# Attention loops turned to chunk, pair, unit, with two heads in the row halves of TensorE and the mix ahead of the scores

### What does this kernel compute?

```python
q = (x @ Wq + bq).reshape(B, N, H, hd)      # B=4, N=3136, H=8, hd=8; k and v alike
scores = jnp.einsum('bihd,bjhd->bhij', q, k) / sqrt(hd)
scores = scores + col_bias[None, :, None, :]   # one bias per head and key
attn = softmax(scores, axis=-1)
out = jnp.einsum('bhij,bjhd->bihd', attn, v).reshape(B, N, D)
return out @ Wo + bo
```

### What was edited?

- Attention now loops over 28 chunks of queries (all images), in each over 4 pairs of heads, and in each pair over 24 units of one key tile. A unit is one score tile for each of the two heads; q and k rows of a head fill 64 rows (six products of the bf16 parts instead of nine, plus bias and shift), head 0 in rows 0 to 63 and head 1 in rows 64 to 127 of the array.
- The exponential of a unit is still 128x896. The tails of both heads are one matmul and one exponential of 128x448.
- A round is two units. TensorE issues the mix of round r (four matmuls, two tiles by two heads, in the four column groups), and behind it the scores of units 2r+3 and 2r+4.
- The token stage stores q and k in this row layout, with 12 stores per chunk instead of 2. The projection phase is gone: each chunk's sums are stored, loaded back, normalised and projected during the next chunk.

```diff
-BIAS_ROW = 9 * HD
+HROWS = 64
+Q_PARTS = (0, 0, 0, 1, 1, 2)
+K_PARTS = (0, 1, 2, 0, 1, 0)
+BIAS_ROW = len(Q_PARTS) * HD
...
-                    for i in range(2):
-                        sp.dma_start(k.d_qk[:, i, b * C:b * C + C, bass.ds(c * CH, CH)].rearrange("j r n -> r j n"),
-                                     part[i * C:i * C + C]).then_inc(stored, 16)
+                    for i, (d_rows, parts) in enumerate(((k.d_q, Q_PARTS), (k.d_k, K_PARTS))):
+                        for s, a in enumerate(parts):
+                            sp.dma_start(d_rows[b * H:b * H + H, s * HD:s * HD + HD, bass.ds(c * CH, CH)],
+                                         part[i * C:i * C + C, a, :]).then_inc(stored, 16)
...
+    ITERS = B * NCH
+    UNITS = KT - 1
     AHEAD = 3
     RING = 6
+    ROUNDS = UNITS // 2
+    TAIL_EXP_AT, TAIL_MIX_AT = 2, 4
+    PROJECT_PAIR, PROJECT_AT = 1, 6
...
+                def scores(it, p, u):
+
+                    if u == 0:
+                        pe.wait_ge(q_in[p], it * 16 + 16)
+                    pe.wait_ge(e_rdy, it * PER_IT + p * UNITS + u + 1)
+                    for h in range(2):
+                        at = slice(h * HROWS, h * HROWS + HROWS)
+                        m = mm(p_sc[u % AHEAD][:, h, 0:CH], kst[p][at, u * P:u * P + P], qst[p][at, :],
+                               start=True, stop=True)
                     m.then_inc(s_rdy, 1)
...
+                def tail_scores(it, p):
+                    pe.wait_ge(te_rdy, it * PAIRS + p + 1)
+                    mm(p_side[:, 0:CH], kst[p][:, (KT - 1) * P:NP], qst[p][:], start=True, stop=True).then_inc(t_rdy, 1)
+
+                def mix(it, p, r):
+                    if r == 0:
+                        pe.wait_ge(mx_out, it * PAIRS + p + 1)
+                    pe.wait_ge(e_rdy, it * PER_IT + p * UNITS + 2 * r + 2 + AHEAD)
+                    for g in range(2):
+                        t = 2 * r + g
+                        for h in range(2):
+                            o32 = 64 * h + 32 * g
+                            m = mm(p_mx[o32:o32 + HD + 1, 0:CH], vst[p][:, h, t, :], probs[:, t % RING, h, :],
+                                   start=(r == 0), stop=(r == ROUNDS - 1))
                     m.then_inc(used, 1)
...
+                def project(it):
+                    pe.wait_ge(o_rdy, it + 2)
+                    for j in range(4):
+                        m = mm(p_side[0:TM, j * C:j * C + C], o[:, j * TM:j * TM + TM], k.wo[:], start=True, stop=True)
+                    m.then_inc(y_sum, 1)
+
+                def iteration(it, first, last):
+                    for p in range(PAIRS):
+                        if not first and p == PROJECT_PAIR + 1:
+                            pe.wait_ge(y_rdy, it)
+                        tail_scores(it, p)
+                        for r in range(ROUNDS):
+                            mix(it, p, r)
+                            if r == TAIL_MIX_AT:
+                                tail_mix(it, p)
+                            for u in (2 * r + AHEAD, 2 * r + AHEAD + 1):
+                                if u < UNITS:
+                                    scores(it, p, u)
+                                elif p + 1 < PAIRS:
+                                    scores(it, p + 1, u - UNITS)
+                                elif not last:
+                                    scores(it + 1, 0, u - UNITS)
+                            if not first and p == PROJECT_PAIR and r == PROJECT_AT:
+                                project(it - 1)
...
+                with act.Fori(0, ITERS) as it:
+                    for p in range(PAIRS):
+                        for u in range(UNITS):
+                            act.wait_ge(s_rdy, it * PER_IT + p * UNITS + u + 1)
+                            if u % 2 == 0:
+                                act.wait_ge(used, it * R_PER_IT + p * ROUNDS + u // 2 + 1)
+                            a(probs[:, u % RING], p_sc[u % AHEAD][:, :, 0:CH], ACT.Exp).then_inc(e_rdy, 1)
+                            if u == TAIL_EXP_AT:
+                                act.wait_ge(t_rdy, it * PAIRS + p + 1)
+                                act.wait_ge(t_used, it * PAIRS + p + 1)
+                                a(ptail[:], p_side[:, 0:CH], ACT.Exp).then_inc(te_rdy, 1)
...
+                with dve.Fori(1, ITERS) as it:
+                    iteration(it, False)
+                normalise(ITERS - 1)
+                add_residual(ITERS - 1)
```

More of the change, by code:

```diff
@@ L89, in __init__ @@
         self.bo = keep("attn_bo", [TM, C], F32)
-        self.wo = keep("attn_wo", [P, C], F32)
+        self.wo = keep("attn_wo", [C, C], F32)
         self.ident = keep("ident", [P, P], F32)
@@ L96, in __init__ @@
         self.flag = keep("need_maximum", [1, 1], I32)
[L98 to L104, removed]
+        self.d_q = scratch("q_rows", [B * H, HROWS, NP], BF16)
+        self.d_k = scratch("k_rows", [B * H, HROWS, N], BF16)
+        self.d_mx = scratch("mixed_rows", [PAIRS, P, CH], F32)
 def setup_phase(k):
@@ L199, in _ @@
                 load(k.bo[:], io["L0_attn_bo"].partition_broadcast(TM))
-                for half in range(2):
-                    load(k.wo[half * C:half * C + C, :], io["L0_attn_Wo"])
+                load(k.wo[:], io["L0_attn_Wo"])
                 load(k.ident[:], io["c_ident"])
-                sp.wait_ge(zeroed, 1)
-                for bh in range(B * H):
-                    sp.dma_start(k.d_shift[bh], zero[:]).then_inc(written, 16)
+                sp.dma_start(k.d_q[:, BIAS_ROW:HROWS, :],
+                             io["c_q_rows"].unsqueeze(0).to_broadcast([B * H, HROWS - BIAS_ROW, NP])).then_inc(written, 16)
+                sp.dma_start(k.d_k[:, SHIFT_ROW:HROWS, :],
+                             io["c_k_rows"].unsqueeze(0).to_broadcast([B * H, HROWS - SHIFT_ROW, N])).then_inc(written, 16)
                 sp.wait_ge(rowed, 1)
                 for b in range(B):
-                    sp.dma_start(k.d_bias[b * H:b * H + H].rearrange("h a n -> (h a) n"), rows[:]).then_inc(written, 16)
-                sp.wait_ge(written, 16 * (B * H + B))
+                    sp.dma_start(k.d_k[b * H:b * H + H, BIAS_ROW:SHIFT_ROW, :], rows[:, 0:N]).then_inc(written, 16)
+                sp.wait_ge(written, 16 * (2 + B))
             @block.gpsimd
             def _(pool):
-                nc.gpsimd.memset(zero[:], 0.0).then_inc(zeroed, 1)
                 pool.wait_ge(indexed, 1)
@@ L622, in _ @@
                 v.memset(k.values[:, :, 0:KT - 1, HD], 1.0).then_inc(ones, 1)
-                v.memset(k.values[0:TAIL, :, KT - 1, HD], 1.0).then_inc(ones, 1)
+                for i in range(2):
+                    v.memset(k.values[i * TAIL:i * TAIL + TAIL, i::2, KT - 1, HD], 1.0).then_inc(ones, 1)
                 def take_products(it):
@@ L670, in _ @@
                         n = min(8, KT - 8 * g)
[L671 to L675, removed]
+                        if n == 8:
+                            v.tensor_tensor(k.values[:, b * H:b * H + H, 8 * g:8 * g + n, 0:HD],
+                                            p_v[g % 2][:, 0:n * C].rearrange("p (t h d) -> p h t d", h=H, d=HD),
+                                            k.bv[:].rearrange("p (h d) -> p h d", d=HD).unsqueeze(2).to_broadcast(
+                                                [P, H, n, HD]), ALU.add).then_inc(v_rdy, 1)
+                            continue
+                        for i in range(2):
+                            at = slice(i * TAIL, i * TAIL + TAIL)
+                            v.tensor_tensor(k.values[at, b * H + i:b * H + H:2, KT - 1, 0:HD],
+                                            p_v[g % 2][at, 0:C].rearrange("p (h d) -> p h d", d=HD)[:, i::2, :],
+                                            k.bv[at, :].rearrange("p (h d) -> p h d", d=HD)[:, i::2, :],
+                                            ALU.add).then_inc(v_rdy, 1)
                 take_products(LAST - 1)
@@ L689, in _ @@
                 dve.wait_ge(flagged, 1)
[L692 to L737, removed]
 def maximum_phase(k):
@@ L885, in attention_phase @@
+    SPARE = RING // 2
+    PER_IT = PAIRS * UNITS
+    R_PER_IT = PAIRS * ROUNDS
+    TAIL_EXP_AT, TAIL_MIX_AT = 2, 4
+    PROJECT_PAIR, PROJECT_AT = 1, 6
+    assert UNITS % AHEAD == 0 and UNITS % RING == 0
     with ExitStack() as ctx:
@@ L914, in attention_phase @@
         mx_out = sem("mixed_taken")
-        stored = [sem(f"mixed_stored{i}") for i in range(2)]
-        tail_clean = sem("tail_slot_zeroed")
+        mx_stored = [sem(f"mixed_stored{p}") for p in range(PAIRS)]
         sums_clean = sem("sums_bank_zeroed")
+        carrier = sem("wait_carrier_sp")
+        num_in = sem("numerators_in")
+        step_sem = sem("normalise_step")
+        o_rdy = sem("attn_out_ready")
+        y_sum = sem("projected")
+        y_rdy = sem("residual_added")
         with nc.Block() as block:
@@ L921, in _ @@
             def _(pool):
-                nc.gpsimd.memset(ptail[:], 0.0).then_inc(tail_clean, 1)
```

(194 more changed lines are left out.)

242 lines of the change are left out of this document (55 added, 187 removed).

### What did one profiled run look like?

How to read it: one execution, slowest core, us unless ns; L and a number is a source line. 1 busy time by engine, 2 the same in 40 slices (tenths; PEclk the granted TensorE clock), 3 DMA queues, 4 the chain that set the end, 5 groups by cost and what they waited for, 6 DMA issues and landing times. The chain is left out here.

```text
span 4143.9 us, 70513 instructions
## 1 busy us (share of the span) xinstructions
PE 3763.9 (91%) x22028; PEld 1078.4 (26%) x22028; DVE 964.0 (23%) x2112; ACT 2934.5 (71%) x3851; POOL 202.0 (5%) x280
## 2 busy tenths in 40 slices
PE   0799969999999999999999999999994258999998
PEld 0244412222222222222222222222222242333332
DVE  5454400000000000000000000000012685555555
ACT  0343369999999999999999999999992123555554
POOL 2100000000000000000000000000001120000101
PEclk9788889999999999999999999999996558999999
DMA  1211100000100000010000000000105300000000
GB/s 17 48 44 38 27 23 18 23 13 13 25 16 13 16 24 13 13 23 17 13 16 25 13 13 22 18 13 14 37 5 106 80 0 2 5 6 4 4 4 7
DMA packets 55562, 86.42 MB, mean 21 GB/s; under 512 B 24028, under 2 KB 48748, under 8 KB 53864
## 3 DMA queue, kind: packets, MB, share of 16 engines
q1 hardware_dynamic: 54728, 85.95, 9.1%
q0 software_dynamic: 800, 0.04, 0.1%
HBM read 57.04 MB, written 28.93 MB: 21 GB/s over the span
## 5 line engine op out<-in xcount | busy, mean ns | idle before, releaser
L1050 ACT ACTIVATE probs<-p_scores 128x896 f32<-128x896 f32 x2688 | 2319.4, 915 | 231.9 <-PE p_scores L971 227.4
L971 PE MATMUL p_scores<-stage_q,stage_k 128*128 (+1 forms) x5376 | 1288.3, 355 | 28.6 <-DMA stage_q<-shift_parts 28.6
L987 PE MATMUL p_mixed<-probs,stage_v 128*9 128x448 f32 x10752 | 1262.5, 541 | 0.1
L971 PEld LDWEIGHTS p_scores<-stage_q,stage_k 128*128 128x128 bf16 x5376 | 416.0, 98 | 1264.0 <-ACT probs L1050 840.9
L1068 DVE COPY mixed<-p_mixed 128x448 f32 x224 | 139.9, 625 | 2454.5 <-PE p_mixed L987 2454.5
L1711 ACT ACTIVATE hidden_relu<-p_hid,expert_b 128x448 f32<-128x448 f32 x448 | 284.2, 634 | 313.8 <-PE p_hid L1639 302.5
L1770 DVE TENSOR_TENSOR hidden_gated<-p_gb,hidden_relu 128x448 f32<-128x448 f32 x448 | 278.8, 623 | 328.9 <-ACT hidden_relu L1711 259.3
L987 PEld LDWEIGHTS p_mixed<-probs,stage_v 128*9 128x9 f32 x10752 | 159.4, 88 | 498.7 <-ACT probs L1050 332.3
L1639 PE MATMUL p_hid<-x_hi_mid,expert_w_parts 128*128 (+1 forms) x896 | 249.7, 361 | 0.0
L1657 PE MATMUL p_out<-hidden_gated,expert_w 128*64 128x448 f32 x896 | 219.4, 568 | 0.2 <-DVE hidden_gated L1770 0.2
L993 PE MATMUL p_mixed<-probs_tail,stage_v 128*9 128x448 f32 x448 | 206.1, 542 | 0.0
(11 more groups left out here) (202 smaller groups left out, 1848.8 us busy)
## 6 DMA issues: line engine op xcount, KB each, us to landing
stage_q<-qk_parts SPq DMA_DIRECT2D x96, 147.0 KB
stage_k<-qk_parts SPq DMA_DIRECT2D x96, 147.0 KB
mixed<-mixed SPq DMA_DIRECT2D x128, 98.0 KB
numerators<-mixed SPq DMA_DIRECT2D x28, 448.0 KB
qk_parts<-qk_parts_chunk SPq DMA_DIRECT2D x56, 168.0 KB, 2.7
image<-in_x SPq DMA_DIRECT2D x8, 784.0 KB, 8.0
recips<-denominator_recips SPq DMA_DIRECT2D x28, 112.0 KB
out<-y_token_major SPq DMA_DIRECT2D x28, 112.0 KB, 2.0
```

The costliest lines, as they stand in the source:

```text
L971: m = mm(p_sc[u % AHEAD][:, j, 0:CH], stage.kk[i][:, t * P:t * P + P], stage.q[i][:, bass.ds(c * CH, CH)], start=True, stop=True)
L987: m = mm(p_mx[32 * j:32 * j + HD + 1, 0:CH], vst[i][:, t, :], probs[:, t % (RING * UNIT), :], start=(g == 0), stop=(g == BATCHES - 1))
L1050: a(probs[:, at:at + UNIT, :], p_sc[u % AHEAD][:, :, 0:CH], ACT.Exp).then_inc(e_rdy, 1)
```

### How fast was the old version?

| what | value |
|---|---|
| time, median of 3 runs | 4139.23 us (4138.13 to 4141.64) |
| span of the profiled execution | 4143.9 us |
| PE busy | 3763.9 us (91%) |
| ACT busy | 2934.5 us (71%) |
| DVE busy | 964.0 us (23%) |
| DMA moved | 86.42 MB, 55562 packets |
| granted clock, 0 to 700 us | 0.87 |
| granted clock, 700 to 3200 us | 0.99 |
| PE busy, 3200 to 3350 us | 47.03 us of 150 |

### What was predicted before the run?

The prediction took attention to be bound by a chain through TensorE and ScalarE, 2.37 us per round of two units; 4139 + 693 (attention) - 114 (projection) + 20 (stores) = 4738 us, predicted 4740 us, range 4600 to 5080.

### What happened to the run time?

The kernel now needs 12.4% more time.

The changed kernel took 4650.74 us, median of 4 runs (4645.28 to 4653.41), beside 4138.68 us for the kernel before on the same chip (median of 4 runs, 4132.92 to 4141.64): a ratio of 1.1237, 95% interval [1.1221, 1.1253]. It is slower by 12%. The profiled execution spans 4651.6 us, where the one before spans 4143.9 us.

The account below looks back on a forecast made before the run.

Parts of the forecast that it names:

- The mechanism: Attention rounds: mix waits for the second exponential, later scores stand behind it, ScalarE has one scored unit left, 0.85 us.
- The chain: Attention: a round of two units costs 0.915 + 1.46 = 2.37 us, 3275 us in all, 693 us more than now.
- the two handoffs: In each attention round: about 0.12 us to TensorE, then 0.36 us for a matmul to land and 0.11 us to ScalarE.
- the tail mix: In one attention round of twelve, it adds some 0.8 us per pair of heads and chunk.
- The row halves: Attention scores: two heads' scores can run side by side; if not, 0.19 us a round is added, 250 us in all.
- The projection's term: Projection phase after attention: most of its busy and idle TensorE time is removed, 36 + 78 = 114 us saved.
- The twelve stores: Token stage: twelve small stores per chunk where there were two add about 20 us.
- The clock risk: TensorE idles about half of each round; a lasting clock fall would bring near 6000 us, one chance in ten.
- The time of the other side: Attention: if the mix did not delay ScalarE, 24 x 0.85 + 0.5 = 20.9 us a pair, about 3790 us.

Follow-up runs that it names:

- another kernel: The changed kernel with the scores of one unit in front of the mix and those of the other behind it; 3845.26 us, ratio 0.9294.

### Why was the prediction right, and which of its terms were off?

**The mechanism was right.** The prediction said that the mix ahead of the scores makes a chain of exponential, mix, scores and exponential, as ScalarE has only one scored unit left when the mix starts. This is the main cause of the measured slowdown: the span grew by 508 us, attention alone by 522.5 us, and the other stretches nearly cancel (74.6 us more, 99.7 us less and 10.3 us more). With the scores put back in front of the mix, and nothing else, the kernel took 3780.37 us instead of 4650.74 us, and ScalarE's wait for scores fell from 234 to 2.4 us in a millisecond. With the scores of one of the two units in front of the mix and the other's behind it, it took 3845.26 us, and ordinary rounds had no gap. With the order alone put into the kernel before (mix first, the scores of two units behind it), that took 4979.54 us instead of 4139.42 us.

**The chain was sized a little too long.** The prediction gave a round of two units 0.915 + 1.46 = 2.37 us and a pair of heads 29.2 us; measured are 2.25 us and 27.7 us, so attention grew by 522.5 us where the sum had 693 us. The step that was mis-sized is the two handoffs: from the end of an exponential to the mix it took 0.055 us (0.97 - 0.915) and not 0.12 us, and from the start of the scores to ScalarE 0.41 us and not 0.36 + 0.11 = 0.47 us. The rows of the kernel before don't show 0.12 us as such. The nearest is 0.10 us, from the end of an exponential (3106.94 + 0.92) to the next scores (3107.96), and there TensorE wasn't free: its scores followed its own mix by 0.87 us (3107.09 to 3107.96), so that start was set by the mix and not by the exponential. The mix (0.87 us) and the tail mix (0.73 us more in its round, given as 0.8) were right. An error of 0.125 us counts 1344 times: 168 us, nearly the whole miss of this term.

**The row halves overlap, as the sum assumed.** The two heads of a unit use 64 rows of the array each. Four score matmuls of 64 rows are over 0.55 us after the first starts, four of 128 rows 0.93 us after. A lone matmul takes 0.355 us, so the four of 64 rows added one step of about 0.19 us, and not three. The Trainium skill, "TensorE: Matmul & The Clock Gate", section "The mechanism", says that tiles in different row groups of the array work at the same time; the trace agrees.

**The projection's term was nearly right.** The projection phase was to save 114 us; measured from the last mix to the norm, 120.5 us became 20.8 us, 99.7 us less. What is left is one chunk's store, load, sum, reciprocal and projection, which no later chunk hides.

**The twelve stores were, for their size, the term most off.** The token stage stores q and k with twelve small stores per chunk where there were two. The prediction gave them about 20 us without reading the time that one store occupies the queue. They cost more than three times that: the time to the first score grew by 74.6 us (by 65 and 68 us in the two kernels of the experiments that differ only in the order of the scores), and with two stores in place of twelve (attention then reading constants) the token stage shrank from 458 to 374 us and the kernel from 4650.74 to 4584.45 us. The store of the parts became a loop of its own, 14.16 us a chunk where the stage's other work takes 10.76 us: each issue comes about 0.8 us after the one before it, so twelve take 9.43 us and two take 1.39 us.

**The clock risk did not come.** The prediction had TensorE idle for about half of each round and gave a lasting fall of its clock one chance in ten. TensorE was busy 66% of the attention stretch, with gaps of 0.82 us in each round of 2.25 us, and the granted clock stayed at 1.00, 2.4 GHz. In the token stage it was 0.86 before and 0.78 after (130 to 510 us). That is not the main thing that lengthened the stage: in another kernel, at 0.85 and with twelve stores, it still took 447 us where it took 385 us before.

**The time of the other side was close, in part by luck.** The prediction said that about 3790 us would result if the mix didn't delay ScalarE; its own terms add up to 4139 - 2582 + 2341 - 114 + 20 = 3804 us. The kernel with the scores in front of the mix took 3780.37 us, by errors that partly cancel: attention took 2239.6 us and not 2341 us, as the unbroken pace is 0.81 us an exponential and not 0.85 us, while the stores, the projection and the rest cost 48, 14 and 10 us more than was said. The 0.85 us had been read from a kernel whose TensorE was itself the limit. In mid attention it was busy 1000 of 1000 us:

```profile
1500.00:2500.00 1000.00, 1000.00 (x6505) 232.59 (x6501) 54.35 (x87) 924.77 (x1128) 4.93 (x13) 1.00 0.07 17
```

In the row of seven exponentials behind that figure four steps from start to start are 0.80 to 0.82 us long and two are 0.92 us. Behind each of the two longer steps the exponential starts 0.04 us after the end of the scores that it needs: ScalarE waited a little for them.

The sum of the prediction, 693 - 114 + 20 = 599 us, met 508 us: 170 us too much in attention, partly offset by 55 us too little for the stores, 14 us too much taken off for the projection, and 10 us in the norm and expert phase that no term covered and whose cause stays open.

### What carries over to other kernels?

In a loop where two engines feed each other, count how much finished work the waiting engine still holds at the moment when the other starts its long job; if this is shorter than the job plus the work behind it plus both handoffs, the engines run in turn. Here one unit (0.81 us) stood against 1.33 us and two units (1.62 us) hid it: moving the scores of one of the two units ahead of the mix won back 805 of the 870 us that moving both did. When a store is split into many, multiply the step from one issue to the next by their count (here the step was 0.8 us for stores of 64 rows and of 192 rows alike), and hold it against the time in which its buffer must be free again.

### What did the runs show of the hardware?

- An exponential of 128x896 alone lasts 0.915 us, but in an unbroken row one is done every 0.81 us. In such a row (the kernel with the scores in front of the mix) the recorded starts are 0.80 us apart and the ends 0.81 us, so each record is longer than the one before, and their mean is 1.048 us. A pace is to be read from the ends in a row or from a whole round of the loop, not from the mean of one. From the Trainium skill, "ScalarE: Activation LUTs", section "What ACT_TABLE_LOAD costs", an estimate for 896 elements with immediate scale and bias is 186 + 746 = 932 ns for one and 839 ns in a row; the traces show 915 and 810 ns.
- A store of 64 rows of 896 bytes and one of 192 such rows take the same time of the issuing queue, 0.61 and 0.60 us, and in both cases the next starts about 0.8 us after the one before it. The load of queries, 128 rows of 896 bytes, takes 0.34 us in the kernel with the scores in front. So the number of rows doesn't set this time in the stores; what makes the load shorter was not tried.
- Gaps of 0.82 us in every 2.25 us, for three milliseconds (700 to 3700 us), left the granted clock at 1.00.
